# A new order for the first two token groups, the second norm turned in x's bank, and the output sum on GpSimd

**Profiler page.** One profiled execution on the slowest core, in us unless ns is written; L12 is line 12 of the kernel. 1 busy time (PEld: TensorE's weight loads), 2 busy tenths in 40 slices (PEclk: granted clock), 3 DMA queues, 4 the chain that ended last, 5 costly groups with the idle time before them and its releaser, 6 DMA issues.

```text
span 172.1 us, 7425 instructions; the slowest of 8 cores (169.8 to 172.1 us)
## 1 busy us (share of the span) xinstructions
PE 158.7 (92%) x3148; PEld 143.1 (83%) x3148; DVE 133.6 (78%) x367; ACT 126.1 (73%) x316; POOL 56.7 (33%) x68
## 2 busy tenths in 40 slices
PE   5889977898999999999999999999999999889892
PEld 5589866796899899988998899988998899768691
DVE  4667465797877888897888888988798876799863
ACT  8628999697569967898589866986699579823350
POOL 5105156205460545133621364134605440500200
PEclk9969999999999999999999999999999999999999
DMA  5790000001000000040004000400010001001011
GB/s 131 216 298 30 2 4 4 2 10 58 0 4 4 4 4 0 6 122 11 0 0 126 4 4 4 115 12 4 4 63 4 4 0 63 5 4 63 4 60 62
DMA packets 6849, 6.51 MB, mean 38 GB/s; under 512 B 928, under 2 KB 6816, under 8 KB 6816
## 3 DMA queue, kind: packets, MB, share of 16 engines
q1 hardware_dynamic: 6816, 6.03, 11.7%
HBM read 3.93 MB, written 2.10 MB: 35 GB/s over the span
## 4 chain that ended last, share of the span: by engine, by line
PE 40%; issue 28%; DVE 15%; POOL 8%; DMA 4%; ACT 3%; SPq 1%; POOLq 0%; DVEq 0%
PE bank L1044 14%; POOL rstd L356 6%; PE bank_y L1186 5%; PE bank_y L1174 5%; DMA w_nat<-in_L_attn_W_v_dram 4%; PE bank_scores L1150 3%; DVE xn L805 3%; PE bank L1215 3%; DVE stats L699 2%; PE bank_kv L1129 2%; DVE yn L774 2%; DVE rden L770 1%; PE bank L1061 1%; POOL q_par L363 1%; ACT v_pair L493 1%
## 5 line engine op out<-in xcount | busy, mean ns | idle before, releaser
L493 ACT ACTIVATE v_pair<-bank 32x128 f32<-32x128 f32 x128 | 35.0, 273 | 3.0
L356 POOL TENSOR_TENSOR rstd<-ve,minus_half 128x2 f32<-128x2 f32 x15 | 12.7, 848 | 47.5 <-DVE ve L708 47.4
L363 POOL TENSOR_TENSOR q_par<-phi_q,par_mask 128x1024 f32<-128x1024 f32 x8 | 15.2, 1894 | 17.8 <-DVE phi_q L736 17.8
L386 POOL TENSOR_TENSOR state<-kv_run,pair_mask 128x544 f32<-128x544 f32 x15 | 16.7, 1112 | 1.2
L486 ACT ACTIVATE v_state<-bank 32x512 f32<-32x512 f32 (+3 forms) x32 | 16.1, 576 | 0.1
L1044 PE MATMUL bank<-xT_hi,w_hi 128*128 128x256 f32 x64 | 15.0, 318 | 0.5 <-DVE xT_lo L728 0.5
L382 POOL TENSOR_TENSOR kv_run<-kv_raw,kv_run 128x136 f32<-128x136 f32 x13 | 7.1, 544 | 21.8 <-ACT kv_raw L473 16.7
L746 DVE TENSOR_TENSOR probs<-bank_scores,causal 128x512 f32<-128x512 f32 x16 | 11.0, 689 | 4.1 <-PE bank_scores L1150 4.1
L1150 PE MATMUL bank_scores<-q_par,phi_k 32*32 32x64 f32 x1024 | 13.7, 222 | 0.0
L1044 PE MATMUL bank<-xT_hi,w_lo 128*128 128x256 f32 x64 | 13.2, 289 | 0.0
L1044 PE MATMUL bank<-xT_lo,w_hi 128*128 128x256 f32 x64 | 13.2, 289 | 0.0
(11 more groups left out here) (198 smaller groups left out, 445.9 us busy)
## 6 DMA issues: line engine op xcount, KB each, us to landing
x_sb<-in_L_attn_x_dram SPq DMA_DIRECT2D x8, 256.0 KB, 3.1
out_dram<-out_sb SPq DMA_DIRECT2D x7, 256.0 KB, 2.1
w_nat<-in_L_attn_W_q_dram SPq DMA_DIRECT2D x1, 256.0 KB, 4.4
w_nat<-in_L_attn_W_k_dram SPq DMA_DIRECT2D x1, 256.0 KB, 6.1
w_nat<-in_L_attn_W_v_dram SPq DMA_DIRECT2D x1, 256.0 KB, 7.0
w_nat<-in_L_attn_W_o_dram SPq DMA_DIRECT2D x1, 256.0 KB, 7.5
w_nat<-in_L_ffn_W_r_dram SPq DMA_DIRECT2D x1, 256.0 KB, 7.6
w_nat<-in_L_ffn_W_k_dram SPq DMA_DIRECT2D x1, 256.0 KB, 7.8
```

Of the source, the lines that this page charges most:

```text
L356: g.tensor_tensor(out[:, :], ve[:, :], minus_half[:, :], ALU.pow).then_inc(signal, 1)
L363: g.tensor_tensor(q_par[:, m % 2].rearrange("p b g r q -> p (b g) r q"), phi_q[:, :, :].rearrange("p b (g q) -> p (b g) q", q=CHUNK).unsqu ...
L386: g.tensor_tensor(by_slot(n), wide(kv_run[:, n % 2]), slot_mask, ALU.mult).then_inc(state_ready, 1)
L493: a.activation(v_pair[key_rows(slot, c), m % 2, c].rearrange("p t b r s w -> p (t b) r s w")[:, :, :, slot, 0:DH], pairs[c * CHUNK:(c + 1) ...
```

**Starting point.**

| measure | before |
|---|---|
| median of 3 runs | 173.66 us (172.11 to 174.37) |
| the profiled execution's own time | 173.84 us |
| its span, slowest core (8 cores: 169.8 to 172.1) | 172.1 us |
| TensorE products busy | 158.7 us (92%), 3148 instructions |
| VectorE busy | 133.6 us (78%), 367 |
| ScalarE busy | 126.1 us (73%), 316 |
| GpSimd busy | 56.7 us (33%), 68 |
| chain of waits, by engine | PE 40%, issue 28%, DVE 15%, POOL 8%, DMA 4%, ACT 3% |
| in 40 slices, PE | 5889977898999999999999999999999999889892 |
| in 40 slices, granted clock | 9969999999999999999999999999999999999999 |

**Reference program.**

```python
def _layernorm(x, axis=-1, eps=1e-05):
    m = jnp.mean(x, axis=axis, keepdims=True)
    v = jnp.var(x, axis=axis, keepdims=True)
    return (x - m) / jnp.sqrt(v + eps)

# attention: B = 16, T = 1024, D = 256, H = 16 heads of 16, C = 64; N = T // C
q = (x @ W_q.T).reshape(B, T, H, dk); k, v likewise
phi_q = elu_plus_1(q).reshape(B, N, C, H, dk); phi_k likewise; vc = v by chunks
KV = jnp.einsum('bnchk,bnchv->bnhkv', phi_k, vc); Ksum = phi_k.sum(axis=2)
# S_prefix, z_prefix: sums of KV and Ksum over the chunks before
inter = jnp.einsum('bnchk,bnhkv->bnchv', phi_q, S_prefix)
z_inter = jnp.einsum('bnchk,bnhk->bnch', phi_q, z_prefix)
attn = jnp.einsum('bnihk,bnjhk->bnhij', phi_q, phi_k) * mask
intra = jnp.einsum('bnhij,bnjhv->bnihv', attn, vc)
z_intra = attn.sum(axis=-1).transpose(0, 1, 3, 2)
y = (inter + intra) / jnp.clip((z_inter + z_intra)[..., None], 1e-06, None)
return y.reshape(B, T, H * dv) @ W_o.T

# feed-forward
x_prev = jnp.concatenate([jnp.zeros((B, 1, C), x.dtype), x[:, :-1, :]], axis=1)
xr = mu_r * x + (1.0 - mu_r) * x_prev
xk = mu_k * x + (1.0 - mu_k) * x_prev
r = jax.nn.sigmoid(xr @ W_r.T)
k_act = jnp.square(jax.nn.relu(xk @ W_k.T))
out = r * (k_act @ W_v.T)

# the whole
x = x + attention(layernorm(x))
x = x + feed_forward(layernorm(x))
```

**Change tried.** The first two groups are written out in an order of their own on TensorE, VectorE, ScalarE and GpSimd instead of passing through the loop. The weights are turned between the products of group 0, in banks 1, 2, 3, y, 2, kv and 2 in place of banks of their own, and the two keep_warm calls of twelve products are replaced by a few 128x128 products of the identity at the very start. VectorE instead of ScalarE makes the copies of the turned W_o, W_r, W_k and W_v of the feed-forward and half of group 0's copies into v_pair; GpSimd instead of ScalarE and VectorE clears the second value buffers and writes the columns of ones, by copies from masks. In every group the turn of the second norm (turn_x2) writes bank 0 instead of bank 1 and stands behind the second scores instead of ahead of them. GpSimd instead of VectorE adds x2 to the gated values, for every group but the last. The diff, cut to its core:

```diff
         turn_banks = [bank[1][:, :], bank[2][:, :], bank[3][:, :],
-                      bank_scores[:, 0], bank_scores[:, 1], bank_y[:, :], bank_kv[:, :]]
+                      bank_y[:, :], bank[2][:, :], bank_kv[:, :], bank[2][:, :]]
         ps_w = [b.rearrange("p (a n) -> p a n", a=KB) for b in turn_banks]
-        EARLY, LATE = (WQ, WK, WV), (WO, FR, FK, FV)
+        EARLY = (WQ, WK, WV)
         feat = [b[:, :].rearrange("p (a n) -> p a n", a=KB) for b in bank]
         ps_xT, ps_q, ps_k = feat[0], feat[1], feat[2]
         ps_ktok = bank[1][:, :].rearrange("p (t n) -> p t n", t=TILES)
         ps_yT = bank[0][:, :]
         ps_v = bank[3][:, :].rearrange("p (t n) -> p t n", t=TILES)
-        ps_x2T, ps_fk = feat[1], feat[3]
-        ps_idle = bank_kv[:, :].rearrange("p (a n) -> p a n", a=KB)
+        ps_x2T, ps_fk = feat[0], feat[3]
         ps_r = bank[2][:, :].rearrange("p (t n) -> p t n", t=TILES)
         ps_wo = bank_y[:, :].rearrange("p (t n) -> p t n", t=TILES)
         bank_fo = bank[2][:, :]
...
+            def clear_values(n):
+                g.memset(v_state[:, n].rearrange("p t c h w -> p (t c h w)"), 0.0).then_inc(v_zeroed, 1)
+            def clear_pairs(n):
+                g.memset(v_pair[:, n].rearrange("p c t b r s w -> p (c t b r s w)"), 0.0).then_inc(v_zeroed, 1)
+            def ones_columns(n):
+                pool.wait_ge(v_zeroed, 2 * (n + 1))
+                g.tensor_copy(v_state[:, n, :, :, :, DH], ladder[:, :].unsqueeze(1).unsqueeze(3)
+                              .to_broadcast([P, TILES, CHUNKS, HEADS])).then_inc(v_ones, 1)
+                for low, mask in enumerate((pair_mask, rolled_mask)):
+                    g.tensor_copy(
+                        v_pair[:, n, low::2, :, :, :, :, DH].rearrange("p c t b r s -> p c (t b r) s"),
+                        mask[:, :].unsqueeze(1).unsqueeze(1).to_broadcast([P, CHUNKS // 2, TILES * KB * 2, SLOTS]))\
+                     .then_inc(v_ones, 1)
+            def residual(m):
+                pool.wait_ge(gated_ready, m + 1)
+                if m >= 2:
+                    pool.wait_ge(out_stored[m % 2], 16 * (m // 2))
+                g.tensor_tensor(out_sb[:, m % 2], gated[:, :], x2[:, m % 2], ALU.add).then_inc(out_ready, 1)
...
-            for i in range(MACROS):
-                if i >= 1:
-                    run_state(TILES * i - 1)
+            pool.wait_ge(xn1_ready, TILES)
+            pool.wait_ge(masks_ready, 3 + 3 * SLOTS)
+            ones_columns(0)
+            clear_values(1)
+            clear_pairs(1)
+            ones_columns(1)
+            rstd(1, ve1, rstd1, ve1_ready, rstd1_ready)
+            pool.wait_ge(xn1_ready, 2 * TILES)
+            parity_q(0)
+            clear_keys(1)
+            rstd(2, ve1, rstd1, ve1_ready, rstd1_ready)
+            run_state(0)
+            run_state(1)
+            parity_q(1)
+            run_state(2)
+            rstd(0, ve2, rstd2, ve2_ready, rstd2_ready)
+            pool.wait_ge(xn2_ready, TILES)
+            for i in range(2, MACROS):
+                run_state(TILES * i - 1)
+                if i >= 3:
+                    residual(i - 3)
                 parity_q(i)
                 if i + 1 < MACROS:
                     rstd(i + 1, ve1, rstd1, ve1_ready, rstd1_ready)
-                if i >= 1:
-                    rstd(i - 1, ve2, rstd2, ve2_ready, rstd2_ready)
-                if i >= 1:
-                    pool.wait_ge(xn2_ready, TILES * i)
+                rstd(i - 1, ve2, rstd2, ve2_ready, rstd2_ready)
+                pool.wait_ge(xn2_ready, TILES * i)
                 run_state(TILES * i)
-                if i == 0:
-                    clear_keys(1)
+            residual(LAST - 2)
             for t in range(TILES):
                 pool.wait_ge(ve2_ready, LAST + 1 + t)
                 g.tensor_tensor(rstd2[:, t:t + 1], ve2[:, t:t + 1], minus_half[:, t:t + 1],
                                 ALU.pow).then_inc(rstd2_ready, 1)
+            residual(LAST - 1)
...
             weights_hi((WQ,))
             round_x(0)
-            weights_hi((WK, WV))
-            for i in range(MACROS):
-                if i >= 1:
+            weights_hi((WK,))
+            raw(0, ps_q, q_relu, q_exp, pe_q, phi_q_ready, q_raw_ready)
+            weights_hi((WV,))
+            raw(0, ps_k, k_relu, k_exp, pe_k, phi_k_ready, k_raw_ready)
+            round_x(1)
+            keys_by_token(0)
+            values_for_state(0)
+            values_for_pairs(0, (0,))
+            raw(1, ps_q, q_relu, q_exp, pe_q, phi_q_ready, q_raw_ready)
+            copy_sums(0)
+            values_for_pairs(0, (1,))
+            copy_sums(1)
+            raw(1, ps_k, k_relu, k_exp, pe_k, phi_k_ready, k_raw_ready)
+            values_for_state(1)
+            keys_by_token(1)
+            round_y(0)
+            copy_sums(2)
+            values_for_pairs(1, (0, 1))
+            round_x(2)
+            values_for_pairs(1, (2,))
+            copy_sums(3)
+            values_for_pairs(1, (3,))
+            keep_x2T(0)
+            for i in range(2, MACROS):
+                if i >= 3:
                     copy_sums(TILES * i - 1)
                 raw(i, ps_q, q_relu, q_exp, pe_q, phi_q_ready, q_raw_ready)
-                if i == 1:
-                    clear_values(1)
-                    round_f()
-                if i >= 2:
-                    relu_keys(i - 2)
-                    square(i - 2)
-                    round_xr(i - 2)
-                    round_act(i - 2)
+                if i == 2:
+                    round_xk(0)
                 raw(i, ps_k, k_relu, k_exp, pe_k, phi_k_ready, k_raw_ready)
-                if i == 0:
-                    weights_hi(LATE)
-                if i >= 1:
-                    round_y(i - 1)
+                round_xr(i - 2)
+                relu_keys(i - 2)
+                square(i - 2)
+                round_act(i - 2)
+                round_y(i - 1)
                 values_for_state(i)
                 keys_by_token(i)
-                if i >= 2:
-                    half_sigmoid(i - 2)
+                half_sigmoid(i - 2)
                 values_for_pairs(i, (0, 1))
                 copy_sums(TILES * i)
                 if i + 1 < MACROS:
                     round_x(i + 1)
-                values_for_pairs(i, (2,))
-                if i >= 1:
-                    keep_x2T(i - 1)
-                values_for_pairs(i, (3,))
-                if 1 <= i <= SPLIT:
+                values_for_pairs(i, (2, 3) if i == LAST else (2,))
+                keep_x2T(i - 1)
+                if i < LAST:
+                    values_for_pairs(i, (3,))
+                if i <= SPLIT:
                     round_xk(i - 1)
...
-            def clear_pairs(n):
-                v.memset(v_pair[:, n].rearrange("p c t b r s w -> p (c t b r s w)"), 0.0).then_inc(v_zeroed, 1)
-            def ones_columns(n):
-                dve.wait_ge(v_zeroed, 2 * (n + 1))
-                for c in range(CHUNKS):
-                    v.memset(v_state[0:(c + 1) * CHUNK, n, :, c, :, DH:VW], 1.0).then_inc(v_ones, 1)
-                for slot in range(SLOTS):
-                    for low in range(2):
-                        v.memset(v_pair[key_rows(slot, low), n, low::2, :, :, :, slot, DH:VW]
-                                 .rearrange("p c t b r w -> p c (t b r) w"), 1.0).then_inc(v_ones, 1)
+            def w_o_halves():
+                dve.wait_ge(w_turned, WO + 1)
+                v.tensor_copy(w_hi[:, WO], ps_w[WO]).then_inc(w_hi_ready, 1)
+                weights_lo((WO,))
+            def keep_f(n):
+                dve.wait_ge(w_turned, n + 1)
+                if n == FV:
+                    v.tensor_scalar(f_t[:, n - FR], ps_w[n], 0.5, None, ALU.mult).then_inc(f_ready, 1)
+                else:
+                    v.tensor_copy(f_t[:, n - FR], ps_w[n]).then_inc(f_ready, 1)
+            def f_high(j):
+                dve.wait_ge(f_ready, j + 1)
+                v.tensor_copy(f_hi[:, j], f_t[:, (FK, FR, FV)[j] - FR]).then_inc(f_hi_ready, 1)
+            def f_low(j):
+                dve.wait_ge(f_hi_ready, j + 1)
+                v.tensor_tensor(f_lo[:, j], f_t[:, (FK, FR, FV)[j] - FR], f_hi[:, j].bitcast(F32),
+                                ALU.subtract).then_inc(f_lo_ready, 1)
+            def first_pairs(chunks):
+                dve.wait_ge(v_ready, CHUNKS)
+                dve.wait_ge(v_ones, ONES)
+                pairs = ps_v.rearrange("p t (b s r d) -> p (t b) s r d", s=SLOTS, r=2, d=DH)
+                for c in chunks:
+                    for slot in range(SLOTS):
+                        v.tensor_copy(
+                            v_pair[key_rows(slot, c), 0, c].rearrange(
+                                "p t b r s w -> p (t b) r s w")[:, :, :, slot, 0:DH],
+                            pairs[c * CHUNK:(c + 1) * CHUNK, :, slot]).then_inc(v_ready, 1)
...
             normal1(0)
             weights_lo((WQ,))
             rest_x(0)
-            weights_lo((WK, WV))
```

(237 more changed lines are left out.)

5 lines of the change are left out of this document (1 added, 4 removed).

**Effect.** Run time went up by 0.81%.

The kernel after takes 174.63 us (median of 20 executions) against 173.48 us before. The ratio is 1.0081, with a 95% interval from 1.0056 to 1.0105: a little slower, where 169.1 us had been forecast.

A forecast was written before the change was run, and what follows sets the result against it. The prediction took TensorE to bound the kernel past its first 50 us, so gains came from the beginning: 2.9 + 1.4 + 0.8 = 5.1 us, less 0.5 us, giving 173.7 - 4.6 = 169.1 us, range 166.0 to 172.6.

The forecast's parts named there:

- Turning xn2 behind the last scores should fit at no cost: In a steady group, turning xn2 behind the last scores, in the bank of x, fits behind rest_x: no cost.
- The forecast's other side: First two groups still paced by other engines, turn_x2 waiting 0.4 us in six groups: the 5.1 us eaten, 173.9 us.
- The sum moved to GpSimd, counted at nothing: Past 50 us freeing VectorE cannot pay; the last group's two moved sums lie beside other waits: counted at nothing.
- The two keep_warm calls, 2.9 us: At the beginning, two removed keep_warm calls of six pairs of products, 1.45 us each, save 2.9 us together.
- The first queries 0.8 us sooner: At 8 to 12 us, first queries no longer wait behind W_v's turn and transfer: about 0.8 of 0.84 us idle.
- Half of the 2.8 us of idle time between 20 and 36 us, 1.4 us: In the first groups, ScalarE hands away clearing and copies, its chain shortens, about half of TensorE's idle time returns: 1.4 us.
- The terms of the beginning: Savings at the beginning, 2.9 + 1.4 + 0.8 = 5.1 us, less 0.5 us for extra GpSimd and VectorE work: 4.6 us.

**Why the prediction was wrong.**

The main cause of the measured outcome is two parts of the change that the forecast put at nothing and that cost 4.1 us together, against 2.15 us won by the new beginning, where 4.6 us had been forecast. The two are about equally large.

The first is the new loop that comes with turning the second norm in x's bank (bank 0). It makes each of four groups 0.85 us longer (18.95 instead of 18.1 us, 3.3 us together) and gives 1.3 us back at the end. The second is the sum of x2 and the gated values on GpSimd: with it alone back on VectorE the kernel took 172.34 us instead of 174.63 us, 2.3 us less by the median core, all of it behind the eighth turn of x. With the old loop put back as well, behind the new beginning, a group took 18.2 us and the kernel 170.17 us.

By median cores the change comes apart into three parts. The new beginning alone takes 170.3 us to 168.15 us, 2.15 us won. The new loop with the sum on VectorE takes that to 169.95 us, 1.8 us lost. The sum on GpSimd takes it to 172.25 us, 2.3 us lost. The parts are not quite additive, and the chips differ by up to 0.4 us: put on GpSimd in the old kernel, with nothing else changed, the sum cost 1.1 us.

- **"Turning xn2 behind the last scores should fit at no cost": wrong, and a step that failed.** The forecast looked at turn_x2, the turn of the second norm, alone. Bank 0 is free only when VectorE has read the next x from it, so turn_x2 stands 0.85 us of products later. What hangs on it, up to xk_lo, which the feed-forward keys (ffn_keys) read, needs 4.4 us, and before the change xk_lo was only 0.17 us early; so the new loop takes the product keys ahead of ffn_keys to cover that. Then only the products values and turn_y stand between the second attend and the gate product, while VectorE needs 2.73 us there for the output of the attention, the next statistics and xr_lo, which the gate product reads: TensorE waited 0.71 us for it in each group with the sum on VectorE. With keys put back a group took 18.7 us and TensorE waited 0.34 us for xk_lo. With VectorE's xr_lo ahead of the statistics it took 18.6 us, and TensorE waited 0.36 us for bank 0. Each fix moved the wait, and only the whole old order removed it. The two fixes together were not run. The forecast's other side, a wait of turn_x2 for the reading of bank 0 at 0.4 us a group, had this sign; the measured loss is twice that and stands elsewhere, and the wait that it named appeared only in the kernel with xr_lo taken ahead.
- **The sum moved to GpSimd, counted at nothing: wrong at the end, right in the middle.** It was right that it can't pay where TensorE is busy. But it is not free. With it the last state took 1.68 instead of 0.73 us and the last xr mixes 2.15 instead of 1.14 us, and the stretch behind the eighth turn of x took 44.7 us instead of 42.3 us. In the middle the slow mixes (2.47 us) cost nothing: with 1.44 us the group was as long.
- **The two keep_warm calls, 2.9 us: over-sized.** On core 0 TensorE had been idle for 0.78 us right behind the second call, waiting for xn2: the call filled a wait, and its removal only lengthens that. Up to the fourth turn of x TensorE's busy time fell by only 1.0 us by the median of the cores (47.4 to 46.3 us), as eight idle products more stand at the start and between the first turns. No run took the calls alone, so what each gave is open.
- **The first queries 0.8 us sooner: not there.** By the median of the eight cores they begin at 9.2 us after and at 9.3 us before. The 0.84 us were the wait of core 7 for the transfer of W_v, which differs from core to core (0.48 us on core 0, none listed on core 4). After, the queries wait for xT_lo instead, 0.17 us on each core, behind the added idle products and the first turn of x, which begins at 6.96 or 6.97 us on every core before and at 6.96 to 7.91 us after.
- **Half of the 2.8 us of idle time between 20 and 36 us, 1.4 us: about right in size, given back in part.** Between 18 and 35.2 us TensorE is idle for 2.9 to 3.0 us on every core before and for 1.0 to 1.4 us after, 1.5 us or more of it gone. But before the queries of group 2 it now waits 1.25 us for xT_lo, since VectorE has the statistics of the first x2 in front of it. All in all the beginning brought 2.55 us by the fourth turn of x by the median core (1.8 us on core 0) and 2.15 us over all, instead of the 4.6 us forecast. The terms of the beginning were together over-sized by 2.45 us, as much as either of the two losses.
- **The sum.** By the median core 2.55 us won, 3.35 us lost in four groups, 1.15 us lost at the end: 1.95 us slower. The measured time, of the slowest core, rose by less, 1.15 us, as half of the executions of before have a core with a clock of about 0.99 and those of after have none. Whether the new beginning keeps it away is open: with the same beginning, two of the changed kernels had such a core in 2 and in 5 of 10 executions.

At the end two things overlap. With the new loop and the sum on VectorE the stretch behind the eighth turn is 1.3 us shorter than before (42.3 against 43.6 us). That turn_x2 behind the scores no longer holds them up while xn2 is awaited would fit; no run took it alone, and it is not shown.

**What to carry to other kernels.**

When a shared bank is given to another tile, follow not the moved product but everything that must be moved to make room for it, and then redo the sum for each product that lost its cover: time from the releasing product through the other engines, against the products left in between. In a loop where the busiest engine is full by 99%, an order that looks neutral has next to nothing to win and can cost, and its slack is read from how early each operand is ready (here 0.5 us for xr_lo and 0.17 us for xk_lo), not from the idle time. An element-wise sum handed to GpSimd can make the VectorE instruction beside it longer by about 1 us (state 1.68 instead of 0.73 us). That is free where VectorE's result is not awaited, as it was here in the middle, and it is paid in full at the end of the kernel; look there above all.

**What the runs showed of the hardware.**

GpSimd's sum of two SBUF tensors and VectorE's mixes, which read two SBUF tensors as well, do not share: they take turns. After, the first mix of a pair took 1044 ns and the second 1504 ns instead of about 480 ns; they stood beside GpSimd's state (to 99.44 us) and then its sum (to 100.86 us), and each ended about 0.3 us behind it. The Trainium skill, "SBUF — State Buffer", section "Who interferes with whom", says that a VectorE instruction with two SBUF inputs contends with a GpSimd instruction that reads SBUF, that the ports they share are an exclusive lock, and that the order of issue decides which of them is blocked. The trace agrees.

With the sum moved later on GpSimd (85.17 to 86.47 us), VectorE's yT_lo, which reads one input from PSUM, took its usual 0.68 us beside it from 85.16 us on, while the pair of normalisations of x behind it took 1.19 us instead of 0.73 us, the first of them 0.86 us instead of 0.41 us, though each reads one SBUF tensor (and two scalars from SBUF). Why these were held up is open.

VectorE's rounding of 128x512 values took 414 ns from SBUF and 684 ns from PSUM. Groups of instructions by line and form, core 0 after (busy us, mean ns, idle before):

```profile
L752 DVE CAST f_hi<-f_t 128x512 fp32r<-128x512 f32 x3 | 1.2, 414 | 0.0
L738 DVE CAST w_hi<-bank_y 128x512 fp32r<-128x512 f32 x1 | 0.7, 684 | 0.0
```

The Trainium skill, "VectorE: DVE Perf Modes", section "Why PSUM operands drop a tier", has it that the mode that uses both SBUF read ports for one tensor is out of reach for a PSUM operand; the two times agree with that.
